# Two z banks and three y banks instead of three and two, with new lists of the work beside the expert loop

## The chip, the cores and the metric

The kernel runs on all 8 cores of one Trainium2 chip. Each core takes 8 of the 64 batch elements; the cores exchange nothing. The metric is device time in microseconds of the slowest core.

## What is computed

Each batch element has 128 tokens of width 128. Four residual layers follow each other, each fed with a layer norm of the running x:

```python
x = x + gnn0(ln(x), adj)      # agg = adj @ h; h' = (1+eps) h + agg; relu(h' W1 + b1) W2 + b2, hidden 256
x = x + moe0(ln(x))           # top 2 of 8 experts, weight 1 each; gelu(h W1[e] + b1[e]) W2[e] + b2[e], hidden 256
x = x + gnn1(ln(x))           # two graph convolutions in each of five groups of the tokens 0 to 24, fused by weights
x = x + moe1(ln(x))           # top 2 of 8 experts with softmax weights, hidden 128, residual on the normed tokens
```

The third layer changes only tokens 0 to 24 of every element; the other 103 tokens pass it as they are.

## The kernel before

A "block" is one batch element, 128 tokens by 128 features. The expert layers are one loop over 48 steps `i`. Steps 0 to 23 are layer 0: three groups of 2, 4 and 2 blocks, 8 experts each, with two hidden halves. Steps 24 to 39 are layer 1 on the tokens that the third layer leaves alone, two packs of 3 blocks, 8 experts each. Steps 40 to 47 are layer 1 on the core tokens of all elements, packed into 2 blocks; they need the third layer to be finished.

TensorE (PE) does `z_mm(i, c)`, three matmuls (high and low parts) of up to 512 columns into one of the `Z_RING` PSUM banks of z. ScalarE (ACT) does `gelu` from that bank into one of 8 buffers `hid`. Two steps later (`LAG = 2`) PE does `y_mm(i - 2, part)`, 128 by 128 matmuls into one of the `Y_RING` banks of y. VectorE (DVE) does `acc`, which multiplies each block of y by the token's expert weight and adds it to the output (L534, one instruction for each block, about a third of a microsecond). So a z bank is free again when gelu has read it (`gelu_done`), a y bank when both halves of `acc` have (`acc_done`). PSUM has eight banks: three for z, two for y, and `pa`, `pb`, `pc` for all the rest.

"All the rest" are the steps beside the loop, and their place is written out by hand in one list for each engine: `PE_PLACES`, `ACT_PLACES`, `DVE_PLACES`, `POOL_PLACES`. An entry `(step, n, i, part)` says that the engine issues this step in iteration `i`, at place `part` of 0 to 3; `-1` is ahead of the loop. In an iteration PE runs z (first half), place 0, first half of y(i-2), place 1, z (second half, layer 0 only), place 2, second half of y(i-2), place 3. DVE runs first half of acc(i-3), places 0 and 1, second half of acc(i-3), places 2 and 3. The engines run their lists in order and wait on semaphores. GpSimd (POOL) has only a plain sequence.

The steps that matter below. Ahead of and early in the loop, for a group `n` of blocks: `stats0`, `norm0` (layer norm; POOL computes the power for rstd, and under the name `norm0` adds a bias to x), `eye`, `agg0`, `hid0`, `hid0_end`, `x1` (first layer), then `stats1`, `norm1`, `xt0` (transpose; ACT copies the high part, DVE the rest), `score0`, `rows0`, `b2mix0`, `b2add0` (routing and the second bias). `split` cuts a piece of expert weights into two parts, on ACT and DVE. `warm` (`keep_warm`, L943) are matmuls on zeros into y bank 1; their numbers stand in `WARM = (14, 10, 4, 5, 4, 6, 6, 6)`. For layer 1 there are `stats3`, `norm3`, `xt1`, `score1`, `rows1`, `b2mix1`, `b2add1` for each pack. The third layer is `stats2`, `norm2`, `agg1`, `hid1`, `supp_t`, `supp`, `conv`, `fuse`, `x3c`; after it come `stats4`, `norm4`, `xt2`, `score2`, `rows2`, `b2mix2`, `b2add2` for the last eight steps.

SyncE issues all loads at the start in one queue, and at fixed points of the loop small copies inside SBUF and the stores.

Of the kernel before, what the change touches and what calls it, by code (L numbers as in the profile page):

```python
# [44 lines left out]
L1_END = [GROUPS * E + (m + 1) * E for m in range(PACKS)]  # L45
BLOCKS = ([g for g in SIZES], [TAKERS] * PACKS, [PACKS])
LAG = 2
Z_RING = 3
HID_RING = 8
Y_RING = 2  # L50
T = 512

PIECE = 512
# [16 lines left out]


PE_PLACES = [
    ("warm", 0, -1, 0), ("agg0", 0, -1, 0), ("warm", 1, -1, 0), ("hid0", 0, -1, 0), ("hid0_end", 0, -1, 0),
    ("warm", 2, -1, 0), ("warm", 3, -1, 0), ("x1", 0, -1, 0), ("agg0", 1, -1, 0), ("warm", 4, -1, 0),
# [7 lines left out]
    ("supp_t", 0, 33, 2), ("supp", 0, 34, 2), ("conv", 0, 35, 0), ("fuse", 0, 36, 1), ("xt2", 0, 39, 0),  # L82
    ("score2", 0, 39, 3), ("rows2", 0, 42, 0), ("b2mix2", 0, 42, 1),
]
ACT_PLACES = [
# [7 lines left out]
]  # L93
DVE_PLACES = [
# [4 lines left out]
    ("split", 2, -1, 0), ("split", 3, 1, 3), ("xt0", 1, 3, 0), ("block", 0, 4, 1), ("score0", 1, 4, 2),  # L99
    ("x1", 2, 6, 1), ("b2add0", 0, 7, 3), ("split", 4, 8, 1), ("stats1", 2, 8, 2), ("norm1", 2, 9, 1),  # L100
    ("block_scale", 0, 10, 3), ("xt0", 2, 11, 2), ("score0", 2, 12, 3), ("b2add0", 1, 14, 0),
    ("block_turn", 0, 16, 0), ("fuse_w", 0, 17, 0), ("stats3", 0, 18, 3), ("fuse_end", 0, 19, 3), ("norm3", 0, 20, 3),
# [5 lines left out]
]  # L108


def spread(places):
# [4 lines left out]


POOL_PLACES = [
# [5 lines left out]
]  # L124
# [30 lines left out]
def part_blocks(g, part):  # L155
    return range(part * (g // 2), g if part else g // 2)
# [6 lines left out]
def program(nc, a, outs):  # L163
    ctx = ExitStack()
    with ctx:
# [3 lines left out]
        def psum(name):  # L169
            return ctx.enter_context(nc.psum_tensor(name, [P, T], F32))  # L170
# [99 lines left out]

        z = [psum(f"z{n}") for n in range(Z_RING)]
        y = [psum(f"y{n}") for n in range(Y_RING)]
        pa = psum("pa")
# [104 lines left out]
        def _(act):  # L378
# [3 lines left out]
            def gelu(i, c):  # L382
# [3 lines left out]
                if q >= HID_RING:  # L386
                    act.wait_ge(s["y_done"], CHUNKS[q - HID_RING][0] + 1)
                bias = e1_b1[:, e:e + 1] if kind else e0_b1[:, e * HALVES + c:e * HALVES + c + 1]
                nc.scalar.activation(hid[:, q % HID_RING, 0:w], z[q % Z_RING][:, 0:w], ACT.Gelu, bias=bias)\  # L389
                    .then_inc(s["gelu_done"], 1)  # L390
# [122 lines left out]
        def _(dve):  # L513
# [3 lines left out]
            def acc(i, part):  # L517
# [12 lines left out]
                for j in part_blocks(g, part):  # L530
                    b = groups[kind][n].start + j

                    def add(to, rows):
                        return V.scalar_tensor_tensor(out=to, in0=y[i % Y_RING][rows, j * P:(j + 1) * P],  # L534
                                                      scalar=weights_of[kind][rows, b, e:e + 1], in1=src[rows, b, :],
                                                      op0=ALU.mult, op1=ALU.add)
# [218 lines left out]
        def _(pe):  # L755
# [4 lines left out]
            def z_mm(i, c):  # L760
# [6 lines left out]
                if done > split_seen[0]:  # L767
                    pe.wait_ge(s["w_lo_done"], done)
                    split_seen[0] = done
                if q >= Z_RING:  # L770
                    pe.wait_ge(s["gelu_done"], q - Z_RING + 1)
                at, cols = groups[kind][n], slice(chunk * P, (chunk + 1) * P)
                span = slice(at.start * P, at.stop * P)
                dst = z[q % Z_RING][:, 0:w]
                mm(dst, w_hi[:, cols], xt_hi[kind][:, span], start=True, stop=False)  # L775
# [3 lines left out]
            def y_mm(i, part):  # L779
# [3 lines left out]
                if part == 0:  # L783
# [5 lines left out]
                    pe.wait_ge(s["gelu_done"], FIRST_CHUNK[i] + halves)  # L789
                    if i >= Y_RING:  # L790
                        pe.wait_ge(s["acc_done"], 2 * (i - Y_RING + 1))
                for j in part_blocks(g, part):
                    for c in range(halves):
                        chunk = e * HALVES + c if kind == 0 else 2 * E + e
                        q = FIRST_CHUNK[i] + c
                        piece, at = W1_PIECES + chunk * P // PIECE, chunk * P % PIECE
                        last = mm(y[i % Y_RING][:, j * P:(j + 1) * P], hid[:, q % HID_RING, j * P:(j + 1) * P],  # L797
                                  stage[:, piece, at:at + P], start=(c == 0), stop=(c == halves - 1))
# [274 lines left out]
```

## Time and profile before

| | us |
|---|---|
| median of 3 runs (131.78 to 132.7) | 132.5 |
| the profiled execution, slowest core | 132.35 |
| its span from first to last instruction, core 7 | 130.0 |
| the spans of the eight cores | 128.2 to 130.0 |
| PE busy, core 7 | 119.5 |
| DVE busy, core 7 | 89.4 |

The profiled execution's own time is 2.35 us above its span. A row of the timeline gives start, length, engine, line, operation and tiles; rows of one kind in a row are merged (x8). Matmuls overlap in the pipeline, so what one group of matmuls takes is read from its start to the start of the next one. In brackets stands the idle time of the engine ahead of the row and what ended it.

### The profile page before, as it was taken

The numbers are of one execution on the slowest core, as the hardware profiler recorded it, in microseconds if no ns is written. First come the engines' busy times: TensorE is split into PE (matmuls) and PEld (weight loads), VectorE is DVE, ScalarE is ACT, GpSimd is POOL, SyncE is SP. The second block draws the span as 40 slices with busy tenths as digits, with TensorE's granted clock in tenths as the row PEclk, the third lists the DMA queues.
The fourth block names the chain that finished last, engine by engine and source line by source line (L and its number), as shares of the span: only waits on it lengthen the run. The fifth ranks groups of instructions, "written<-read, shape, count | busy, mean of one in ns | idle before, by whom it ended". The sixth has DMA issues, their size and how long they took to land.

```text
span 130.0 us, 2492 instructions; the slowest of 8 cores (128.2 to 130.0 us)
## 1 busy us (share of the span) xinstructions
PE 119.5 (92%) x853; PEld 105.5 (81%) x853; DVE 89.4 (69%) x364; ACT 53.2 (41%) x106; POOL 19.8 (15%) x29
## 2 busy tenths in 40 slices
PE   6493899999999999999999999999999999997991
PEld 4282549997996899999999799977899799886880
DVE  0627766999656553835366999879998448899772
ACT  4033243774743654444435346441532054334240
POOL 2306700500002200000003230402420000222000
PEclk9999779999999999999999999999999999999999
DMA  5899999600000000000000000000000001000101
GB/s 116 131 285 301 306 324 329 222 21 0 0 5 0 3 8 16 5 0 0 0 0 8 4 20 8 0 0 8 5 3 0 0 19 47 0 0 0 61 5 40
DMA packets 4563, 7.47 MB, mean 57 GB/s; under 512 B 530, under 2 KB 2600, under 8 KB 4424
## 3 DMA queue, kind: packets, MB, share of 16 engines
q1 hardware_dynamic: 4408, 7.23, 19.3%
q8 instruction: 7, 0.11, 0.4%
q10 hardware_dynamic: 144, 0.10, 0.3%
q14 instruction: 4, 0.03, 0.1%
HBM read 6.59 MB, written 0.52 MB: 55 GB/s over the span
## 4 chain that ended last, share of the span: by engine, by line
PE 77%; DVE 10%; issue 6%; DMA 2%; POOL 2%; ACT 1%; DVEq 0%; POOLq 0%
PE y L797 31%; PE z L775 8%; PE z L777 8%; PE z L776 8%; DVE out_r L534 3%; PE pc L909 2%; DMA x_in<-in_x 2%; POOL rstd L470 2%; PE pb L820 2%; PE pc L820 2%; PE pc L827 2%; PE y L943 2%; DVE stats L576 1%; PE pa L868 1%; DVE normed L587 1%
## 5 line engine op out<-in xcount | busy, mean ns | idle before, releaser
L797 PE MATMUL y<-stage,hid 128*128 128x128 f32 x384 | 56.0, 277 | 1.4 <-DVE out_r L534 1.2
L389 ACT ACTIVATE hid<-z,tiny 128x256 f32<-128x256 f32 (+2 forms) x72 | 38.6, 544 | 40.3 <-PE z L777 40.3
L797 PEld LDWEIGHTS y<-stage,hid 128*128 128x128 f32 x384 | 50.6, 191 | 5.2 <-issue 3.6
L775 PE MATMUL z<-xt_hi,w_hi 128*128 128x256 f32 (+2 forms) x72 | 28.9, 402 | 0.0
L534 DVE SCALAR_TENSOR_TENSOR x<-y,chosen,x 128x128 f32<-128x128 f32 x58 | 17.7, 345 | 14.6 <-PE y L797 14.4
L777 PE MATMUL z<-xt_hi,w_lo 128*128 128x256 f32 (+2 forms) x72 | 23.0, 320 | 0.0
L776 PE MATMUL z<-xt_lo,w_hi 128*128 128x256 f32 (+2 forms) x72 | 22.9, 318 | 0.0
L470 POOL TENSOR_TENSOR rstd<-var_eps,pow_half 128x2 f32<-128x2 f32 (+3 forms) x11 | 9.1, 824 | 57.1 <-DVE var_eps L581 57.0
L534 DVE SCALAR_TENSOR_TENSOR out_r<-y,share,out_r 128x128 f32<-128x128 f32 x48 | 13.6, 343 | 3.8 <-PE y L797 3.3
L775 PEld LDWEIGHTS z<-xt_hi,w_hi 128*128 128x128 f32 x72 | 13.8, 191 | 1.7 <-issue 0.9
L777 PEld LDWEIGHTS z<-xt_hi,w_lo 128*128 128x128 f32 x72 | 13.6, 188 | 0.7
L776 PEld LDWEIGHTS z<-xt_lo,w_hi 128*128 128x128 f32 x72 | 13.8, 192 | 0.0
L943 PE MATMUL y<-warm 128*128 128x256 bf16 x55 | 8.8, 315 | 1.1 <-DVE warm L745 1.1
L943 PEld LDWEIGHTS y<-warm 128*128 128x128 bf16 x55 | 5.8, 111 | 3.2 <-DVE warm L745 1.1
L534 DVE SCALAR_TENSOR_TENSOR out_c<-y,share,out_c 128x128 f32<-128x128 f32 x16 | 4.9, 346 | 1.3 <-PE y L797 1.0
L576 DVE BATCH_NORM_STATS2 stats<-x_in 128x6 f32<-128x128 f32 x8 | 1.8, 282 | 5.0 <-DMA x_in<-in_x 5.0
L503 POOL TENSOR_TENSOR fw<-pow_base,fw 128x5 f32<-128x5 f32 x1 | 1.2, 1166 | 25.7 <-DVE fw L720 25.7
L380 ACT ACTIVATE w_hi<-stage 128x512 fp32r<-128x512 f32 x6 | 3.8, 626 | 2.5 <-DMA stage<-in_e_w 2.5
L713 DVE TENSOR_TENSOR w_lo<-stage,w_hi 128x512 fp32r<-128x512 f32 x6 | 4.0, 685 | 0.0
L489 POOL TENSOR_TENSOR power<-pow_base,exponent 128x3 f32<-128x3 f32 (+1 forms) x3 | 2.4, 805 | 8.7 <-DVE exponent L637 8.7
L587 DVE TENSOR_SCALAR normed<-x_in,mean_var,rstd 128x128 f32<-128x128 f32 x8 | 2.7, 390 | 1.4 <-POOL rstd L470 1.4
L810 PE MATMUL pc<-adj,normed 128*128 128x128 f32 x8 | 1.2, 288 | 2.6 <-DVE normed L587 2.6
(170 smaller groups left out, 139.2 us busy)
## 6 DMA issues: line engine op xcount, KB each, us to landing
stage<-in_e_w SPq DMA_DIRECT2D x12, 256.0 KB, 8.5
late_in<-in_late SPq DMA_DIRECT2D x1, 1408.0 KB, 13.6
out_rest<-out_r SPq DMA_DIRECT2D x2, 192.0 KB, 1.9
gnn<-in_gnn SPq DMA_DIRECT2D x1, 320.0 KB, 6.0
x_in<-in_x SPq DMA_DIRECT2D x2, 128.0 KB, 5.4
adj<-in_adj SPq DMA_DIRECT2D x2, 128.0 KB, 5.1
x_in<-in_x SPq DMA_DIRECT2D x1, 256.0 KB, 6.6
adj<-in_adj SPq DMA_DIRECT2D x1, 256.0 KB, 7.1
```

The lines of the kernel that those rows point to most:

```text
L380: return nc.scalar.activation(dst, src, ACT.Copy)
L389: nc.scalar.activation(hid[:, q % HID_RING, 0:w], z[q % Z_RING][:, 0:w], ACT.Gelu, bias=bias)\
L470: nc.gpsimd.tensor_tensor(rstd[k][:, at], var_eps[k][:, at], pow_half[:, 0:at.stop - at.start], ALU.pow)\
L534: return V.scalar_tensor_tensor(out=to, in0=y[i % Y_RING][rows, j * P:(j + 1) * P], scalar=weights_of[kind][rows, b, e:e + 1], in1=src[row ...
L587: last = V.tensor_scalar(normed[k][:, b, :], src[:, b, :], mean_var[k][:, b, 0:1], rstd[k][:, b:b + 1], ALU.subtract, ALU.mult)
L713: V.tensor_tensor(w_lo[:, at], stage[:, i, :], w_hi[:, at].bitcast(F32), ALU.subtract)\
L775: mm(dst, w_hi[:, cols], xt_hi[kind][:, span], start=True, stop=False)
L776: mm(dst, w_hi[:, cols], xt_lo[kind][:, span], start=False, stop=False)
L777: mm(dst, w_lo[:, cols], xt_hi[kind][:, span], start=False, stop=True).then_inc(s["z_ready"], 1)
L797: last = mm(y[i % Y_RING][:, j * P:(j + 1) * P], hid[:, q % HID_RING, j * P:(j + 1) * P], stage[:, piece, at:at + P], start=(c == 0), stop ...
L820: mm(hid0_bank(n, c)[:, 0:g], g0_w1[:, c * P:(c + 1) * P], agg0_t[:, 0:g], start=True, stop=True)\
L943: mm(y[1][:, 0:2 * P], warm[:, 0:P], warm[:, :], start=True, stop=True)
```

## The change

`Z_RING` goes from 3 to 2 and `Y_RING` from 2 to 3. PE then waits, for z of chunk q, for gelu of chunk q-2 instead of q-3, and for y of step i, for the accumulation of step i-3 instead of i-2. The warm-up matmuls write y bank 1 as before. All four lists get a new order. No operation is added, removed or changed in size; `LAG`, `HID_RING` and `WARM` stay. The entries that the prediction speaks of:

```diff
-Z_RING = 3
+Z_RING = 2
-Y_RING = 2
+Y_RING = 3
 PE_PLACES
-    ("warm", 0, -1, 0), ("agg0", 0, -1, 0), ("warm", 1, -1, 0), ("hid0", 0, -1, 0), ("hid0_end", 0, -1, 0),
-    ("warm", 2, -1, 0), ("warm", 3, -1, 0), ("x1", 0, -1, 0), ("agg0", 1, -1, 0), ("warm", 4, -1, 0),
-    ("hid0", 1, -1, 0), ("hid0_end", 1, -1, 0), ("warm", 5, -1, 0), ("xt0", 0, -1, 0), ("x1", 1, -1, 0),
-    ("score0", 0, 0, 2), ("warm", 6, 0, 3), ("warm", 7, 1, 3), ("agg0", 2, 2, 1), ("rows0", 0, 2, 2),
+    ("warm", 0, -1, 0), ("warm", 1, -1, 0), ("agg0", 0, -1, 0), ("warm", 2, -1, 0), ("hid0", 0, -1, 0),
+    ("hid0_end", 0, -1, 0), ("warm", 3, -1, 0), ("x1", 0, -1, 0), ("warm", 4, -1, 0), ("warm", 5, -1, 0),
+    ("warm", 6, -1, 0), ("agg0", 1, -1, 0), ("warm", 7, -1, 0), ("hid0", 1, -1, 0), ("xt0", 0, -1, 0),
+    ("hid0_end", 1, -1, 0), ("score0", 0, 0, 1), ("x1", 1, 0, 2), ("agg0", 2, 1, 3), ("rows0", 0, 2, 0),
...
-    ("xt1", 0, 21, 1), ("score1", 0, 22, 3), ("xt1", 1, 29, 0), ("score1", 1, 31, 0), ("agg1", 0, 31, 3),
-    ("b2mix1", 1, 33, 1), ("supp_t", 0, 33, 2), ("supp", 0, 34, 2), ("conv", 0, 35, 0), ("fuse", 0, 36, 1),
-    ("xt2", 0, 39, 0), ("score2", 0, 39, 3), ("rows2", 0, 42, 0), ("b2mix2", 0, 42, 1),
+    ("xt1", 0, 20, 3), ("score1", 0, 21, 3), ("xt1", 1, 29, 1), ("score1", 1, 30, 3), ("agg1", 0, 31, 0),
+    ("supp_t", 0, 33, 1), ("supp", 0, 34, 0), ("b2mix1", 1, 34, 1), ("conv", 0, 34, 1), ("fuse", 0, 35, 3),
+    ("xt2", 0, 38, 3), ("score2", 0, 39, 3), ("rows2", 0, 42, 2), ("b2mix2", 0, 43, 0),
 DVE_PLACES
-    ("score1", 0, 23, 2), ("norm2", 0, 30, 2), ("norm2", 1, 31, 3), ("score1", 1, 31, 3),
-    ("hid1", 0, 33, 0), ("hid1", 1, 33, 1), ("b2add1", 1, 34, 3), ("conv", 0, 35, 3), ("x3c", 0, 36, 2),
+    ("score1", 0, 22, 0), ("norm2", 0, 23, 2), ("norm2", 1, 29, 0), ("score1", 1, 30, 1),
+    ("hid1", 0, 31, 2), ("hid1", 1, 31, 3), ("b2add1", 1, 34, 1), ("conv", 0, 34, 2), ("x3c", 0, 36, 2),
 POOL_PLACES
-    ("stats0", 0, -1, 0), ("stats0", 1, -1, 0), ("norm0", 0, -1, 0), ("norm0", 1, -1, 0), ("stats0", 2, -1, 0),
-    ("stats1", 0, -1, 0),
+    ("stats0", 0, -1, 0), ("norm0", 0, -1, 0), ("stats0", 1, -1, 0), ("norm0", 1, -1, 0), ("stats1", 0, -1, 0),
+    ("stats0", 2, -1, 0),
```

On DVE `norm1` of group 0 is now issued ahead of `stats0` of group 2 and right behind `split` 0, and on ACT the copy `xt0` of group 0 stands ahead of both `hid0` of group 1.

## Rows read from the trace of the kernel before

**Rows 1.** Spans and granted clock by core (us, mean TensorE clock).
```profile
core 0: 128.5 us, clock 1.000
...
core 5: 129.4 us, clock 0.999
...
core 7: 130.0 us, clock 0.987
```

**Rows 2.** The page of core 7: busy time, and the clock in 40 slices.
```profile
PE 119.5 (92%) x853; PEld 105.5 (81%) x853; DVE 89.4 (69%) x364; ACT 53.2 (41%) x106; POOL 19.8 (15%) x29
...
PEclk9999779999999999999999999999999999999999
...
L389 ACT ACTIVATE hid<-z,tiny 128x256 f32<-128x256 f32 (+2 forms) x72 | 38.6, 544 | 40.3 <-PE z L777 40.3
```

**Rows 3.** Timeline of PE on core 0, 15 to 24 us.
```profile
15.13 1.12 PE L820 MATMUL pc<-agg_t,gnn 128*128 128x512 f32 x2 [0.25 <-ACT agg_t L380]
16.09 1.02 PE L820 MATMUL pb<-agg_t,gnn 128*128 128x512 f32 x2
16.95 0.82 PE L943 MATMUL y<-warm 128*128 128x256 bf16 x6
17.60 0.38 PE L840 MATMUL pa<-tiny,normed 128*128 128x128 f32 x2
17.95 2.05 PE L827 MATMUL pc<-gnn,hid_t 128*128 128x128 f32 x16
19.76 0.36 PE L775 MATMUL z<-xt_hi,w_hi 128*128 128x256 f32 x1
...
20.92 0.83 PE L943 MATMUL y<-warm 128*128 128x256 bf16 x6
21.50 0.37 PE L775 MATMUL z<-xt_hi,w_hi 128*128 128x256 f32 x1
...
22.30 0.83 PE L943 MATMUL y<-warm 128*128 128x256 bf16 x6
23.33 0.61 PE L797 MATMUL y<-stage,hid 128*128 128x128 f32 x4
```

**Rows 4.** Timeline of POOL on core 0, 14 to 16 us.
```profile
14.68 0.70 POOL L470 TENSOR_TENSOR rstd<-var_eps,pow_half 128x2 f32<-128x2 f32 x1
15.56 0.70 POOL L470 TENSOR_TENSOR rstd<-var_eps,pow_half 128x2 f32<-128x2 f32 x1 [0.17 <-DVE var_eps L581]
```

**Rows 5.** Timeline of DVE on core 0, 16 us.
```profile
16.30 0.60 DVE L587 TENSOR_SCALAR normed<-x,mean_var,rstd 128x128 f32<-128x128 f32 x2 [0.82 <-POOL rstd L470]
```

**Rows 6.** Timeline of PE on core 7, hidden layer of group 1 and loop start.
```profile
15.23 2.08 PE L820 MATMUL pc<-agg_t,gnn 128*128 128x512 f32 x2
...
21.25 0.36 PE L775 MATMUL z<-xt_hi,w_hi 128*128 128x256 f32 x1
```

**Rows 7.** Timeline of DVE on core 7, 80 to 128 us.
```profile
80.94 0.20 DVE L631 TENSOR_REDUCE score<-pa 128x24 f32<-128x48 f32 x1
...
101.19 0.38 DVE L701 TENSOR_SCALAR hid<-hid 128x424 f32<-128x424 f32 x1
...
108.35 0.69 DVE L705 TENSOR_TENSOR conv<-pc,late_in 128x512 f32<-128x512 f32 x1 [0.40 <-PE pc L922]
...
121.18 0.42 DVE L558 TENSOR_TENSOR out_c<-pb,out_c 128x256 f32<-128x256 f32 x1 [0.56 <-PE pb L868]
...
127.18 0.61 DVE L534 SCALAR_TENSOR_TENSOR out_c<-y,share,out_c 128x128 f32<-128x128 f32 x2 [0.20 <-PE y L797]
```

**Rows 8.** Windows, core 7: length, busy PE, PEld, DVE, ACT, POOL, clock, DMA.
```profile
64.89:102.08 37.19, 36.81 (x275) 33.34 (x273) 32.13 (x137) 15.07 (x33) 7.67 (x9) 1.00 0.02 5
...
108.35:121.60 13.25, 11.88 (x87) 10.52 (x86) 11.54 (x50) 4.17 (x9) 2.13 (x3) 1.00 0.01 3
```

**Rows 9.** Timeline of PE on core 7, 101 to 120 us.
```profile
101.25 0.91 PE L868 MATMUL pa<-b_diag,rows_t 24*128 24x384 f32 x2
102.08 2.67 PE L909 MATMUL pc<-hid,late_in 128*128 128x200 f32 x20
...
119.98 0.46 PE L797 MATMUL y<-stage,hid 128*128 128x128 f32 x2 [0.59 <-DVE out_r L534]
```

More of the change, by code:

```diff
@@ L72 @@
 PE_PLACES = [
-    ("warm", 0, -1, 0), ("agg0", 0, -1, 0), ("warm", 1, -1, 0), ("hid0", 0, -1, 0), ("hid0_end", 0, -1, 0),
-    ("warm", 2, -1, 0), ("warm", 3, -1, 0), ("x1", 0, -1, 0), ("agg0", 1, -1, 0), ("warm", 4, -1, 0),
[7 rows of a table removed]
-    ("supp_t", 0, 33, 2), ("supp", 0, 34, 2), ("conv", 0, 35, 0), ("fuse", 0, 36, 1), ("xt2", 0, 39, 0),
-    ("score2", 0, 39, 3), ("rows2", 0, 42, 0), ("b2mix2", 0, 42, 1),
+    ("warm", 0, -1, 0), ("warm", 1, -1, 0), ("agg0", 0, -1, 0), ("warm", 2, -1, 0), ("hid0", 0, -1, 0),
+    ("hid0_end", 0, -1, 0), ("warm", 3, -1, 0), ("x1", 0, -1, 0), ("warm", 4, -1, 0), ("warm", 5, -1, 0),
[7 rows of a table added]
+    ("supp", 0, 34, 0), ("b2mix1", 1, 34, 1), ("conv", 0, 34, 1), ("fuse", 0, 35, 3), ("xt2", 0, 38, 3),
+    ("score2", 0, 39, 3), ("rows2", 0, 42, 2), ("b2mix2", 0, 43, 0),
 ]
 ACT_PLACES = [
[7 rows of a table removed]
[7 rows of a table added]
 ]
 DVE_PLACES = [
[4 rows of a table removed]
[L99 to L102, printed above, removed]
[5 rows of a table removed]
[13 rows of a table added]
 ]
```

50 rows, old and new, of tables (ACT_PLACES, DVE_PLACES, PE_PLACES, POOL_PLACES) are left out of this document.

## The prediction, made before the changed kernel was run

> **What bounds the kernel now.** I read the cores first, then the page's busy times, then PE's and DVE's timelines from both ends of the span, and last the windows of two stretches.
>
> The cores [rows 1]: they do the same work, and yet the spans go from 128.2 to 130.0 us. The reader is to see that the slowest, core 7, is 1.5 us behind core 0. That difference arises before the loop. Core 0 begins the hidden layer of group 1 at 15.13 and the loop at 19.76 [rows 3]; core 7 begins the same at 15.23 and 21.25 [rows 6], as its clock is at 7 tenths (a mix of the 1.2 and the 2.4 GHz level) in the slices from 13 to 19.5 us [rows 2]. From the loop's start to the end the two cores need the same 108.7 us (128.5 - 19.76 and 130.0 - 21.25). So I work out the prologue on core 0 and the rest on core 7.
>
> The page [rows 2]: PE is busy for 119.5 us (92%), DVE for 89.4, ACT for 53.2. PE is the bound on average, but not everywhere. In the first window, from step 16 to the start of `supp_t` (64.89 to 102.08), PE is busy for 36.81 of 37.19 us and DVE for 32.13. In the second, from `conv` to `b2add2` (108.35 to 121.60), both are near full: 11.88 and 11.54 us of 13.25 [rows 8]. DVE's busy time there is a chain of short dependent instructions with gaps between them, so 11.54 of 13.25 is almost a full engine. It is the stretch in which PE and DVE alternate, and in which a y bank comes free late: at 119.98 PE has waited 0.59 us for an accumulation [rows 9].
>
> **The change part by part.** No instruction goes or comes. Time can come only from idle time, and from work that PE does today while it has nothing useful, and would do elsewhere.
>
> *Prologue.* Before, PE runs `hid0_end` 1 at 16.09, six warm matmuls at 16.95 (0.65 to the next start), the transpose, `x1` 1 at 17.95 (1.81), and only then z(0) at 19.76; twelve more warm matmuls stand inside the loop, at 20.92 (0.58) and 22.30 (I take the same) [rows 3]. y(0) starts at 23.33. In the new list all of these but six stand ahead of `agg0` 1, in a time when PE waits for the layer norm of group 1 anyway, and the last six behind it, while ACT copies. `x1` 1 moves behind z(0). What z(0) needs is then only `xt0` 0. Its chain: the power for `norm1` 0 takes POOL's turn at 14.68 instead of the one at 15.56 [rows 4], 0.88 earlier, so the norm starts at 16.30 - 0.88 = 15.42 and ends at 16.02 [rows 5]. PE transposes from 16.05 to 16.40 (0.35, as from 17.60 to 17.95), then `hid0_end` (0.86, 16.09 to 16.95) until 17.26; meanwhile ACT and DVE need about 0.4 us each for the two copies of 256 columns (an estimate from the 0.47 to 0.6 us of wider operations in rows 2 and 5). The loop starts at about 17.3. Then PE has, in the new order: two z of step 0 and two of step 1 (0.40 each, half of 21.50 to 22.30), one of step 2, together 2.0; `score0` 0 (0.36, what is left of 19.76 to 20.92 after two z); `x1` 1, 1.81; `agg0` 2 and `rows0` 0, about 0.5 (an estimate: half of the eight blocks' worth of small matmuls in `x1`). That is 4.7, so y(0) is at 22.0, or 22.2 with a gap at each handover, against 23.33, and `agg0` 2 and `rows0` 0 (0.5) are already done, which before still lie ahead. **Gain: 1.1 + 0.5 = 1.6 us.** As a check: 18 warm matmuls leave the path of PE, 0.65 + 0.58 + 0.58 = 1.8 us. Both say the same; I take 1.65. The cover of this gain is DMA: weight pieces must have landed for `split` 1 and y(0) some 1 to 2 us earlier; before, neither PE nor DVE waits for a piece at this point.
>
> *Steps 16 to 33.* PE's own work between 64.89 and 102.08 sums to about 35 us, so about 1.4 us are small waits and 0.84 is `b2mix1` 1 (101.25 to 102.08 is 0.83) [rows 9], which now stands behind `supp_t`. What sets the new time is DVE: `supp_t` needs `hid1`, and before, `hid1` ends at 101.19 + 0.38 = 101.57, from the start of `score1` 0 at 80.94 [rows 7]. In the new order `score1` 0 follows PE's place (21, 3) instead of (22, 3). By the places it can start 13.3 us after step 16 (an estimate: two steps of 2.5 us, four of 1.6, `block_tok`, `xt1`, `score1` with 1.9), at 78.2 in the old clock, 2.7 earlier; but then stand in front of `hid1`: two scores (2.9 each, some 14 dependent instructions of about 0.2 us, as the first at 80.94), acc of steps 19 to 28 (22 blocks at 0.28, a little under half of the 0.61 for two, and four that are cut in two at 0.37, together 7.7), the statistics and norms of pack 1 and of both third layer halves (4.1), both second biases (1.0), `split` 5 (0.7), one xt copy (0.5), two `hid1` (2.05, each one of 0.6 and one of 0.38): about 22 us. Terms without a row here are estimates by size from the rows of 128 to 512 columns (0.4 to 0.7 us). So `hid1` ends at 100.3 and `supp_t` starts at 100.35 instead of 102.08. **Gain: 1.7 us.** In this tally PE is at `supp_t` 0.8 us before `hid1` is done: the early move of `score1` 1 puts 2.9 us of DVE between the y of step 27 and 28, and it is the third y bank that lets PE go on past it. With two banks PE would stop there.
>
> *`supp_t` to `conv`.* Before, `conv` on DVE starts 6.27 us after `supp_t` (108.35 - 102.08) [rows 7, 9]. In the new order this takes in `b2mix1` 1 (0.83), but `conv` stands half a step earlier on PE; the tally gives 6.3. **0.**
>
> *`conv` to `b2add2`.* 13.25 us with DVE at 11.54 [rows 8]. The new order has one more acc (0.87) here, and loses the two waits of 0.56 and about 0.5 us, the first at 121.18 [rows 7] as `rows2` no longer stands ahead of a y that waits for a bank. **-0.2 (a loss).**
>
> *The last eight steps.* Before, from 121.60 to 127.79 is 6.19 us, because y(40) came late (119.98, after 0.59 of waiting [rows 9]) and PE then sets the pace. With a third bank and y(40) ahead of `rows2`, PE is two steps ahead, and DVE sets the pace: 8 steps of 0.61 [rows 7] are 4.9. **Gain: 6.19 - 4.9 = 1.3 us.**
>
> *The z bank.* z of chunk q now waits for gelu of chunk q-2. gelu takes 544 ns on average [rows 2]. Between two z that share a bank PE does one other z and two y halves: at least 0.40 + 2 x 0.36 = 1.1 us (0.36 is an estimate: four y matmuls of the last steps, from 1.6 us for a step of two blocks). So gelu alone has twice the time it needs; with an ACT copy of up to 0.63 us in front of it, it has none to spare. I take 0; the bound above is in the rivals.
>
> *Sum.* 1.65 + 1.7 + 0 - 0.2 + 1.3 = 4.45 us. A tally by hand leaves out gaps at handovers (0.17 in [rows 4]); I take 0.6 back, by choice. 3.85 us off 132.35, the profiled execution's own time, is **128.5 us**; the median of the runs shown lies only 0.15 above that execution.
>
> **The rivals.**
>
> *Only the bank counts* (chance 0.15): the prologue's gain is given back, since a core's time there is set by DMA and clock. For it speaks that core 5 with its clock at 0.999 is 0.9 us behind core 0 [rows 1], and the slowest core counts. Then 132.35 - (1.7 - 0.2 + 1.3 - 0.6 x 2.8/4.45) = 129.9.
>
> *Clock* (0.06). The warm matmuls leave the loop, and PE has new short waits near 16 and 17 us. Core 7 shows the price: in the stretch from 15.2 to the loop it took 6.02 us instead of 4.63 [rows 3, 6]. If two such stretches fell on the slowest core, the prologue's gain would be -1.2 instead of 1.65: 131.3. Against it: more warm matmuls stand ahead of `agg0` 1, where PE was idle. The Trainium skill ("TensorE: Matmul & The Clock Gate", Part 1) says that the low clock is the default and activity lifts it; by that rule the filled gap speaks for a higher clock on core 7, and rows 2 agree in so far as the low slices follow an idle stretch of PE.
>
> *No difference* (0.10). DVE holds everything: the acc that PE gets ahead of must be done anyway, 89.4 us of DVE, and the stall at `supp_t` is 2 us instead of 0.8, as the statistics of the copied tokens wait for DMA. The second and last term fall away, the first is half: 131.5 to 132.5.
>
> *Slower* (0.07): the z ring. If the 1.1 us between two z that share a bank is short by 0.08 us on each of the 72 chunks (copies on ACT ahead of gelu, and two handovers), it costs 5.8 us, more than the sum: 132.35 - 3.85 + 5.8 = 134.3. It decides from 0.055 us for each chunk. Against it: ACT is busy 41% of the time, and in steps of four blocks the distance is above 2 us.
>
> **How the numbers follow.** All terms: 0.62, 128.5, its own range 127.3 to 129.5 (the hop allowance between 0 and double, and the prologue by 0.5). With the rivals the range that leaves out 2 in 10 is 127.2 to 130.9. About 1% (1.3 us) is what a measurement of this kernel can tell. Faster by more than that: 0.62 + 0.15 + half of the clock case + a little of the third, 0.82. Within: 0.11. Slower: 0.07.
>
> **What would show it.** On core 0 of the new profile the loop's first z starts near 17.3 us, y(0) near 22.2. `supp_t` starts about 3.4 us earlier than before on an undisturbed core, with PE idle just ahead of it for `hid1`. No wait of PE for out_r or out_c in the last eight steps, and their DVE rows follow each other without idle time. Waits of PE for gelu ahead of z stay under 0.5 us in all. If the loop starts after 19 us, or PE waits for gelu by more than 2 us in all, the prediction is wrong there.

## The result and the profile after

The changed kernel takes 127.16 us (median of 4 runs, 126.69 to 128.14) beside 132.6 us for the kernel before (131.78 to 133.19). The ratio is 0.9603, 95% interval 0.952 to 0.9686: 4% or 5.3 us faster. Forecast were 128.5 us and 3.85 us. The forecast range began at 127.2 us, so the median lies at its very edge, and below the 127.3 us at which the range of "all terms" began. The profiled execution is the fastest of the four, 126.69 us, with a span of 124.2.

The cores, then the page of the slowest core, which is now core 3 (busy times, clock in 40 slices, two groups):

```profile
core 0: 123.9 us, clock 0.996
...
core 3: 124.2 us, clock 0.999
...
core 7: 124.1 us, clock 1.000
```

```profile
PE 117.2 (94%) x853; PEld 105.0 (85%) x853; DVE 88.6 (71%) x364; ACT 52.9 (43%) x106; POOL 20.3 (16%) x29
...
PEclk9999999999999999999999999999999999999999
...
L389 ACT ACTIVATE hid<-z,tiny 128x256 f32<-128x256 f32 (+2 forms) x72 | 39.0, 544 | 44.3 <-PE z L777 44.1
L797 PE MATMUL y<-stage,hid 128*128 128x128 f32 x384 | 55.5, 276 | 0.0
```

Against [rows 1] core 0 is 4.6 us shorter and core 7 is 5.9 us shorter (130.0 to 124.1). The slices at 7 tenths of [rows 2] are gone. The work is the same (853 matmuls, and gelu takes 544 ns as before). PE's y matmuls have no idle time in front of them any more (0.0; on core 7 of the kernel before it was 1.4 us).

Timeline of PE on core 0, from the aggregation of group 1 to the first y, then core 7, whose rows answer to [rows 6]:

```profile
10.88 1.91 PE L943 MATMUL y<-warm 128*128 128x256 bf16 x16
13.06 1.16 PE L810 MATMUL pc<-adj,normed 128*128 128x128 f32 x8 [0.27 <-DVE normed L587]
14.06 0.82 PE L943 MATMUL y<-warm 128*128 128x256 bf16 x6
14.91 1.12 PE L820 MATMUL pc<-agg_t,gnn 128*128 128x512 f32 x2
16.23 0.44 PE L840 MATMUL pa<-tiny,normed 128*128 128x128 f32 x2 [0.20 <-DVE normed L587]
16.50 1.02 PE L820 MATMUL pb<-agg_t,gnn 128*128 128x512 f32 x2
17.60 0.39 PE L775 MATMUL z<-xt_hi,w_hi 128*128 128x256 f32 x1
...
22.36 0.61 PE L797 MATMUL y<-stage,hid 128*128 128x128 f32 x4
```

```profile
13.17 1.16 PE L810 MATMUL pc<-adj,normed 128*128 128x128 f32 x8 [0.86 <-DVE normed L587]
...
17.70 0.39 PE L775 MATMUL z<-xt_hi,w_hi 128*128 128x256 f32 x1
```

The warm matmuls now stand where PE waited, and the first z comes 4.54 us after the first matmul of `agg0` 1 (17.60 - 13.06). In the kernel before it came 6.48 us after it (13.28 to 19.76 on core 0). Now it is 4.53 or 4.54 us on every core. Before it was 6.37 to 6.48 on seven cores and 7.87 on core 7 (13.38 to 21.25). So core 7 won 3.3 us here where core 0 won 1.9.

One gain lies ahead of this stretch. DVE's layer norm of group 1, core 0, before (with POOL's bias beside it) and after:

```profile
11.66 0.72 POOL L477 TENSOR_TENSOR x_in<-x_in,gnn 128x256 f32<-128x256 f32 x1
11.72 1.51 DVE L587 TENSOR_SCALAR normed<-x_in,mean_var,rstd 128x128 f32<-128x128 f32 x4 [0.82 <-POOL rstd L470]
```

```profile
11.89 1.12 DVE L587 TENSOR_SCALAR normed<-x_in,mean_var,rstd 128x128 f32<-128x128 f32 x4 [0.91 <-POOL rstd L470]
```

The four instructions take 1.51 or 1.52 us on every core of the kernel before, and the first of them 0.74 on core 0 instead of 0.34, while POOL adds the bias of group 0 beside it. The new POOL list has that bias at 8.22, and they take 1.11 or 1.12 on every core. From the start of the statistics of group 1 to `agg0` 1 it is 4.22 or 4.23 us on five cores (4.35 on core 4, 3.80 on cores 6 and 7), where before it was 4.61 to 4.63 on seven and 4.75 on core 1.

POOL and DVE at the start of the chain of `xt0` 0 (these answer to [rows 4] and [rows 5]), core 0:

```profile
14.46 1.07 POOL L470 TENSOR_TENSOR rstd<-var_eps,pow_half 128x2 f32<-128x2 f32 x1
```

```profile
14.30 0.68 DVE L713 TENSOR_TENSOR w_lo<-stage,w_hi 128x512 fp32r<-128x512 f32 x1
15.57 0.60 DVE L587 TENSOR_SCALAR normed<-x,mean_var,rstd 128x128 f32<-128x128 f32 x2 [0.59 <-POOL rstd L470]
```

Before `supp_t`, core 0, PE and then DVE (these answer to [rows 9] and [rows 7]):

```profile
96.72 0.38 PE L797 MATMUL y<-stage,hid 128*128 128x128 f32 x2
97.23 2.67 PE L909 MATMUL pc<-hid,late_in 128*128 128x200 f32 x20
```

```profile
96.79 0.38 DVE L701 TENSOR_SCALAR hid<-hid 128x424 f32<-128x424 f32 x1
...
103.66 0.68 DVE L705 TENSOR_TENSOR conv<-pc,late_in 128x512 f32<-128x512 f32 x1
...
116.24 0.42 DVE L558 TENSOR_TENSOR out_c<-pb,out_c 128x256 f32<-128x256 f32 x1
116.70 2.39 DVE L534 SCALAR_TENSOR_TENSOR out_c<-y,share,out_c 128x128 f32<-128x128 f32 x8
119.28 0.61 DVE L534 SCALAR_TENSOR_TENSOR out_c<-y,share,out_c 128x128 f32<-128x128 f32 x2 [0.19 <-PE y L797]
120.08 1.64 DVE L534 SCALAR_TENSOR_TENSOR out_c<-y,share,out_c 128x128 f32<-128x128 f32 x6 [0.19 <-PE y L797]
```

`supp_t` (97.23) starts right behind `hid1` (96.79 + 0.38). It comes 0.51 us after the two y matmuls ahead of it, which need 0.22 (three take 0.33 from 47.73 to 48.06), so PE waits 0.29 us; the view of the waits has it at the weight load of `supp_t`, 0.3 us for `hid`. In the last eight steps DVE runs almost without idle time, and PE waits for no bank. The waits of PE on core 0, in us in all, count and longest, are short, and neither a y for an accumulation nor a z for gelu is among them. The longest are:

```profile
PE y L943 <- DVE warm L745: 1.1, 1, 1.1
PE pa L820 <- DMA gnn<-in_gnn: 0.7, 1, 0.7
PE pa L840 <- DVE normed L587: 0.4, 2, 0.2
```

Core 0 of the kernels, each stretch between starts of the same instruction in the timelines (the last one to the end of the last accumulation), in us. E1, E4, E5, E9, E10 and E3 are the experiments below.

| kernel | loop start | y(0) | y(0) to z(16) | z(16) to `supp_t` | `supp_t` to `b2add2` | `b2add2` to the end |
|---|---|---|---|---|---|---|
| before | 19.76 | 23.33 | 40.06 | 37.20 | 19.09 | 6.61 |
| after | 17.60 | 22.36 | 39.19 | 35.68 | 19.01 | 5.48 |
| E1, old orders, banks of after | 20.74 | 24.31 | 40.07 | 37.73 | 18.31 | 6.06 |
| E4, new early orders, banks of after | 17.40 | 22.16 | 39.20 | 37.71 | 18.31 | 6.07 |
| E5, new late orders, banks of after | 19.70 | 23.26 | 40.07 | 36.43 | 19.01 | 5.49 |
| E9, as E4, banks of before | 16.74 | 21.40 | 39.36 | 37.79 | 19.10 | 6.62 |
| E10, as E5, banks of before | 19.68 | 23.25 | 40.08 | 45.63 | 20.26 | 7.41 |
| E3, all new orders, banks of before | 19.14 | 23.80 | 39.36 | 45.93 | 20.20 | 7.43 |

From before to after, the gains on core 0 are 0.97 + 0.87 = 1.84 us up to z(16), 1.52 in the next stretch, 0.08 and 1.13 in the last two: 4.57 us. The absolute start of a loop also moves with the time at which x of group 1 lands (`agg0` 1 starts anywhere from 12.04 to 13.37 on the eight cores of after), so the stretches are what compares well. On core 0 the 1.84 us are 0.38 ahead of `agg0` 1 and 1.62 behind it, less 0.16 by which the statistics of group 1 started later (8.83 against 8.67).

### The profile page after: what moved, and what is told of

Same layout as the page of the kernel before. It is cut to its first block, busy times and chain, and to the rows that moved or that the text cites. A ratio compares the mean times of both kernels' runs of the same rounds, so it can differ in the third digit from the quotient of the medians.

```text
span 124.2 us, 2492 instructions; the slowest of 8 cores (122.9 to 124.2 us)
## 1 busy us (share of the span) xinstructions
PE 117.2 (94%) x853; PEld 105.0 (85%) x853; DVE 88.6 (71%) x364; ACT 52.9 (43%) x106; POOL 20.3 (16%) x29
## 4 chain that ended last, share of the span: by engine, by line
PE 66%; DVE 19%; DMA 6%; issue 3%; POOL 2%; SPq 1%; DVEq 0%; ACT 0%
PE y L797 28%; PE z L775 8%; PE z L777 8%; PE z L776 7%; DMA x_in<-in_x 6%; DVE out_r L534 4%; PE pc L909 2%; POOL rstd L470 2%; DVE stats L576 2%; DVE normed L587 2%; PE pc L827 1%; PE pa L868 1%; PE pb L868 1%; DVE x L534 1%; DVE mean_var L579 1%
## 5 line engine op out<-in xcount | busy, mean ns | idle before, releaser
L534 DVE SCALAR_TENSOR_TENSOR x<-y,chosen,x 128x128 f32<-128x128 f32 x58 | 17.3, 344 | 5.9 <-PE y L797 5.7
L477 POOL TENSOR_TENSOR x_in<-x_in,gnn 128x256 f32<-128x256 f32 (+1 forms) x3 | 3.1, 1039 | 3.2 <-DMA gnn<-in_gnn 1.9
L579 DVE BATCH_NORM_AGGREGATE mean_var<-stats 128x2 f32<-128x6 f32 x26 | 3.0, 163 | 0.4
## 6 DMA issues: line engine op xcount, KB each, us to landing
late_in<-in_late SPq DMA_DIRECT2D x1, 1408.0 KB, 12.6
```

The source lines that it names most:

```text
L579: V.bn_aggr(mean_var[k][:, b, :], stats[k][:, b, :]).then_inc(ln[k]["moments"], 1)
```

## The experiments

**Banks and orders apart.** E1 has the banks alone, E2 takes the third z bank away and adds nothing, E3 has the orders alone.

```diff
 # e1_banks_only: kernel before
-Z_RING = 3
-Y_RING = 2
+Z_RING = 2
+Y_RING = 3
 # e2_no_third_z: kernel before
-Z_RING = 3
+Z_RING = 2
 # e3_orders_only: changed kernel
-Z_RING = 2
-Y_RING = 3
+Z_RING = 3
+Y_RING = 2
-DVE_PLACES: ("x1", 2, 6, 1)
+DVE_PLACES: ("x1", 2, 6, 2)
```

> The kernel before with two z and three y banks, and all lists as before. Theory (the bank lets PE pass DVE's late accumulations, but only lists that use it pay in full): of PE's waits for a y bank (0.5 us near step 26, 0.4 near step 38, 0.6 to 0.8 at step 40, 0.5 in the tail) 1.0 to 1.5 us go: 131.0 to 131.5 against 132.5. Rival A, the bank alone is the whole late gain of 2.7 us: 129.8. Rival B, the lists do everything: 132.5. Rival C, the missing z bank costs something of its own: over 133.

> The kernel before with two z banks and still two y banks; one bank of PSUM lies idle, lists as before. Theory: the third z bank carries nothing; 132.1 as before (131.6 to 132.6). With banks only at 131.82, the third y bank under the old lists is then worth 0.3. Rival: the third z bank is worth 0.5 us or more under the old lists and hides as much gain of the third y bank: 132.7 or more.

> The new lists with three z and two y banks as before; one entry is moved (DVE takes x1 of group 2 half a step later), as two y banks would lock up otherwise. Theory: the early gain stays (1.85 us on core 0), the late gain of 2.7 us is mostly lost, as PE stops for a y bank while DVE is at score1 of pack 1 and at score2: 129.3 to 130.5, with waits of PE for out_r of over 1 us in the late steps. Rival B, the lists do everything: 127.2. Rival A, the bank is the whole late gain: 129.9 and PE's waits for a bank as large as before.

E1: 131.82 us beside 132.1, ratio 0.9962 (0.9926 to 0.9997). E2: 132.98 beside 132.58, 1.0049 (1.0006 to 1.0093). E3: 143.47 beside 132.1, 1.0854 (1.0798 to 1.091). Waits of PE on core 0, first E1, then E3:

```profile
PE z L775 <- ACT hid L389: 0.4, 1, 0.4
```

```profile
PE y L797 <- DVE out_r L534: 6.4, 5, 2.5
PE y L797 <- DVE x L534: 2.4, 2, 1.3
...
PE y L797 <- DVE x_core L534: 1.2, 1, 1.2
```

With the old orders the swap of a bank is worth 0.38%, or 0.5 us. By the table it gives 0.78 and 0.55 us in the last two stretches and costs 0.53 in the one before. E2 splits the swap: the third z bank is worth 0.65 us (0.49% of 132.6), where I had expected nothing, and the third y bank 1.15 us (0.87%); by the intervals each of the two is uncertain by some 0.6 to 0.7 us. "Only the bank counts" is out. But the orders alone make the kernel 11 us slower: my theory, that the bank is needed only in the last eight steps and at one score, had it lose 2 to 3 us against the changed kernel, and it loses 16.6 (12.5% of 132.6). The waits are those of y for a bank, the longest 2.5 us.

**Early and late orders apart.** E4 takes the new places for the work of layers 1 and 2 (`agg0` to `b2mix0`, the splits but the last, warm, block, and also `fuse_w`) and the old ones for the rest. E5 is the mirror of it. Both have two z banks and three y banks.

```diff
 # e4_early_lists, entries picked from PE_PLACES of the changed kernel, and so on in the other lists
-    ("xt1", 0, 20, 3), ("score1", 0, 21, 3),
+    ("xt1", 0, 21, 1), ("score1", 0, 22, 3),
...
-    ("supp_t", 0, 33, 1), ("b2mix1", 1, 34, 1),
+    ("b2mix1", 1, 33, 1), ("supp_t", 0, 33, 2),
 # e5_late_lists, PE_PLACES of the kernel before: the same pairs of lines the other way
```

> Two z and three y banks, the new order for all steps of the first two layers, the old one for the third and fourth. Theory: the early lists' 1.85 us on each core, some clock on the slowest core (0 to 1.4), and 1.0 to 1.5 from the bank: 128.3 to 129.6; on core 0 the loop starts at 17.6 and supp_t is some 35.5 to 37 us after step 16. Rival, the early gain needs the late lists behind it (DVE gives it back): no better than banks only, 131 to 131.5.

> Two z and three y banks, the old order for all steps of the first two layers, the new one for the third and fourth: the other half of the pair. Theory: 2.7 us less than before, 129.8 (129.3 to 130.3), with the loop start at 19.8 on core 0 as before, and supp_t 35.7 us after step 16. Early and late lists add up: (before - banks only) + (banks only - early) + (banks only - late) gives the whole change within 0.7 us. Rival, late lists alone gain under 1 us beyond the bank since PE's own work then bounds: over 130.7.

E4: 128.85 us, 0.9744 (0.9684 to 0.9805). E5: 130.02 us, 0.9843 (0.9772 to 0.9913). The parts add up: the banks 0.38%, the early orders another 2.18, the late ones another 1.19, together 3.75% of the 3.97% of the whole. In the table each gain stays mostly in its own stretch. E4 has the short 39.20 and the long 37.71, E5 the long 40.07 and the short 36.43. Not quite, though: from z(16) to `supp_t` the new late orders win 1.30 us behind the old early ones (37.73 to 36.43) and 2.03 behind the new ones (37.71 to 35.68).

**Which order needs the bank.** E9 and E10 are E4 and E5 with the banks of before.

```diff
 # e9_early_two_y: e4 (and DVE "x1" 2 at 6, 2); e10_late_two_y: e5
-Z_RING = 2
-Y_RING = 3
+Z_RING = 3
+Y_RING = 2
```

> New order for the first two layers, old for the third and fourth, with three z and two y banks (DVE takes x1 of group 2 half a step later, as two y banks would lock up otherwise). Beside the early lists with three y banks (128.85) it gives what the bank is worth in layers 1 and 2. Theory, from the run with all new lists and two y banks, whose waits of PE for x and x_core on core 0 sum to 3.6 us: 131.5 to 133, so that the early lists gain nothing without the bank. Rival (the early lists' gain lies before the first accumulation and needs no bank): 128.5 to 129.5.

> Old order for the first two layers, new for the third and fourth, with three z and two y banks. Beside the late lists with three y banks (130.0) it gives what the bank is worth in layers 3 and 4. Theory: the waits of PE for out_r in the run with all new lists and two y banks sum to 6.4 us on core 0, and they let its clock fall in some slices: 137 to 140. Rival (those waits came from the early lists' shift): under 133.

E9: 130.38 us beside 131.79, 0.9889 (0.9841 to 0.9938), between my theory (131.5 to 133) and the rival (128.5 to 129.5). E10: 144.26, 1.0965 (1.0883 to 1.1046), above the 137 to 140 expected. So the swap of a bank is worth 1.9 us under the new early and old late orders (1.45% of 131.8), and 14.8 us under the new late ones (11.2%). E9's first two stretches are as short as E4's within 0.2 us, so on core 0 the early orders don't use the bank. What E9 loses against E4 in the table lies in the late stretches, 0.79 and 0.55 us, as it does between E1 and before. It is the late orders that need it, and here is how, in E10: PE and then DVE on core 0, and last the clock by slice on core 0 and on core 2, the slowest.

```profile
97.36 0.91 PE L797 MATMUL y<-stage,hid 128*128 128x128 f32 x6 [1.32 <-DVE out_r L534]
102.80 0.91 PE L797 MATMUL y<-stage,hid 128*128 128x128 f32 x6 [2.46 <-DVE out_r L534]
```

```profile
98.87 0.21 DVE L631 TENSOR_REDUCE score<-pa 128x24 f32<-128x48 f32 x1 [1.40 <-PE pa L853]
...
101.94 0.18 DVE L663 TENSOR_TENSOR share<-picked,per_total 128x24 f32<-128x24 f32 x1
102.05 1.38 DVE L534 SCALAR_TENSOR_TENSOR out_r<-y,share,out_r 128x128 f32<-128x128 f32 x5
```

```profile
PEclk9999999999999999999999999999999999999599
PEclk9999999999999999999999999999965589999999
```

Each engine waits for the other in turn. PE's `score1` matmul stands behind a y that waits for a bank, DVE waits 1.40 us for that matmul, and its `score1` chain (98.87 to 102.05) stands ahead of the accumulation that would free the bank, so PE waits 2.46 us. With three banks PE has a y to run in that time. On core 0 PE waits 10.1 us for y banks in all (6.4, 2.5 and 1.2) against 0.3 in E5. The y and z matmuls of core 0 take 2.8 us more in sum, part of it in one slice near the end where its granted clock is at 5 tenths. Waits and matmuls together are 12.6 us, against 12.4 that E10 ends later than E5 on core 0 (136.63 and 124.26). On core 2 the clock falls right behind the same waits (three slices at 6, 5 and 5 tenths), on core 0 it doesn't.

**The other side of the swap.** How far the z ring is from being the bound: the changed kernel with one z bank and four y banks.

```diff
 # e8_one_z: changed kernel
-Z_RING = 2
-Y_RING = 3
+Z_RING = 1
+Y_RING = 4
```

> The changed lists with one z bank and four y banks. Theory (two z banks are enough since 1.1 us of other PE work lie between two z that share one; with one bank only one y half, 0.36 us, lies between them, against 0.48 of gelu and two handovers): about 0.25 to 0.3 us on each of the 32 chunks of two blocks and the last 8, 0.1 on the 16 of three blocks: 10 to 14 us more, 137 to 141. Rival: the fourth y bank gives something back, under 135. Second rival: waits lower the clock too, over 143.

143.36 us, 1.0856 (1.0776 to 1.0937), 16.6 us more than the changed kernel, at a clock of 0.998 or more on every core. So the clock rival that I had set beside it is out, and the loss was underrated (137 to 141 us expected): it is 16.6 / 72 = 0.23 us for each chunk. On core 0, groups by line and then the waits of PE's weight loads:

```profile
L775 PE MATMUL z<-xt_hi,w_hi 128*128 128x256 f32 (+2 forms) x72 | 29.9, 416 | 6.7 <-ACT hid L389 4.5
```

```profile
PEld z L775 <- ACT hid L389: 11.3, 29, 0.8
```

PE's own idle time ahead of z is 6.7 us, and the rest shows at the weight load, which waits for gelu too, so that the matmuls behind it stretch: z to z in the full steps is 1.74 us (50.02 to 51.76) beside 1.59 in the changed kernel (51.48 to 53.07). One bank makes the ring the bound, two don't.

**The warm matmuls.** The prediction checked its prologue term with 18 warm matmuls that leave PE's path. E6 takes the last twelve out of the kernel before. E7 takes the last four groups (22 matmuls) out of the changed kernel, where they lie ahead of `agg0` 1 and behind it. E12 adds to E6 that DVE does `score0` 0 ahead of `stats1` 1.

```diff
 # e6_no_warm_in_loop and e12_score_first: kernel before
-WARM = (14, 10, 4, 5, 4, 6, 6, 6)
+WARM = (14, 10, 4, 5, 4, 6, 0, 0)
 # e12_score_first besides, DVE_PLACES
-("stats1", 1, -1, 0), ("score0", 0, -1, 0),
+("score0", 0, -1, 0), ("stats1", 1, -1, 0),
 # e7_no_fillers: changed kernel
-WARM = (14, 10, 4, 5, 4, 6, 6, 6)
+WARM = (14, 10, 4, 5, 0, 0, 0, 0)
```

> The kernel before, with WARM (14, 10, 4, 5, 4, 6, 0, 0): the twelve warm matmuls inside the loop are left out (they compute nothing that is used). Theory: they stand on PE's path, 2 times 0.58 us, and PE is never short of real work there: 1.0 to 1.2 us less, 131.0. Rival: they only fill a wait for a weight piece or for DVE, 132.1; or the clock falls without them and it is slower, over 133.

> The kernel before without the twelve warm matmuls in the loop (they compute nothing that is used) and with one entry moved: on DVE score0 of group 0 stands ahead of stats1 of group 1. Beside the same kernel with the old DVE order (132.46, where PE waits 0.86 us for the chosen experts at rows0). Theory (DVE is what bounds this stretch, and a single move only shifts the wait): the wait at rows0 goes, but norm1 of group 1 is 1 to 2 us later and PE waits about 1 us ahead of xt0 of group 1: no gain, 132.0 to 132.8. Rival (the wait at rows0 was all that the warm matmuls filled): 131.3 to 131.7.

> The changed kernel with WARM (14, 10, 4, 5, 0, 0, 0, 0): the 22 warm matmuls around agg0 of group 1 are left out (they compute nothing that is used). Theory (they keep the clock up where the slowest core lost 1.4 us before): on most cores nothing changes, but some cores show slices of low clock near 13 to 20 us, and the slowest core is 0.5 to 1.5 us later, 127.7 to 128.7. Rival (PE idle there costs nothing, the clock is chance): 127.2.

E6: 132.46 us beside 132.58, 1.0006 (0.9968 to 1.0045), where 131.0 was expected. E12: 134.31 beside 131.46, 1.0203 (1.0144 to 1.0261), slower than the 132.0 to 132.8 expected. PE on core 1 of E6, then PE and DVE on core 2 of E12:

```profile
24.14 0.28 PE L859 MATMUL pa<-tiny,chosen 128*16 128x128 f32 x1 [0.86 <-DVE chosen L648]
```

```profile
27.49 0.66 PE L840 MATMUL pc<-tiny,normed 128*128 128x128 f32 x4 [2.38 <-DVE normed L587]
```

```profile
25.93 1.50 DVE L587 TENSOR_SCALAR normed<-x,mean_var,rstd 128x128 f32<-128x128 f32 x4 [1.12 <-POOL rstd L470]
```

The matmuls cost nothing where they stood: without them PE waits for `chosen` of `score0` 0 instead. That wait goes when DVE does the score first, and then `norm1` 1 is late and PE waits 2.38 us for it at `xt0` 1, in place 3 of the loop. The new orders move that transpose to place 6 along with the score, which E12 doesn't. So the early gain comes from several places moved together; no run separates them further.

E7: 129.64 us, 0.9803 (0.9751 to 0.9855), which is 2.0% or 2.6 us more than the changed kernel, where 127.7 to 128.7 was expected. It takes away the matmuls in the gap and the six behind `agg0` 1 together, so it doesn't say which of them count. Its mean clock is 0.969 to 0.982 on all eight cores. PE on core 0, and the clock by slice on core 4, the slowest:

```profile
14.00 2.07 PE L810 MATMUL pc<-adj,normed 128*128 128x128 f32 x8 [2.83 <-DVE normed L587]
16.76 2.08 PE L820 MATMUL pc<-agg_t,gnn 128*128 128x512 f32 x2 [0.69 <-ACT agg_t L380]
```

```profile
PEclk9999855999999999999999999999999999999999
```

The same eight matmuls take 2.07 us here and 1.16 in the changed kernel, and the two of 512 columns 2.08 instead of 1.12: the 1.2 GHz level, after PE stood idle for 2.83 us. The eight still take 1.16 on cores 1 and 2 and between 1.21 and 1.86 on the other five, but the two of 512 columns take 2.07 or 2.08 on all eight cores, where PE had stood idle for 2.12 to 3.65 us ahead of `agg0` 1. The kernel before had one such core, core 7:

```profile
13.38 1.16 PE L810 MATMUL pc<-adj,normed 128*128 128x128 f32 x8 [2.59 <-DVE normed L587]
```

Its two of 512 columns took 2.08 us [rows 6]. Its other cores had stood idle for at most 1.74 us there and took 1.12 or 1.13; in the changed kernel no core has more than 1.33. From `agg0` 1 to the loop the eight cores need 5.28 to 6.19 us instead of 4.54. The Trainium skill ("TensorE: Matmul & The Clock Gate", Part 1) has the low clock as the default that activity lifts, which these rows bear out.

**What is left in the prologue.** `agg0` 1 still waits for the norm of group 1. E11 loads x of group 1 ahead of `gnn0` and lets POOL do the power of its norm first.

```diff
 # e11_x_first: changed kernel, SP; POOL_PLACES has ("stats0", 1) ahead of ("norm0", 0)
             load_group(0)
+            sp.dma_start(x_in[:, gs(1), :].rearrange("p (q b) d -> p q (b d)", q=2),
+                         a["x"][1:3].rearrange("q p d -> p q d")).then_inc(x_loaded[1], 16)
             sp.dma_start(gnn0[:, :], a["gnn0"]).then_inc(s["gnn0_loaded"], 16)
-            load_group(1)
+            sp.dma_start(adj[:, gs(1), :].rearrange("p (q b) d -> p q (b d)", q=2),
+                         a["adj"][1:3].rearrange("q p d -> p q d")).then_inc(adj_loaded[1], 16)
```

> The changed kernel with the x of group 1 loaded ahead of the weights of the first layer and of adj of group 1, and POOL's power for group 1 ahead of the bias of group 0. Theory (the layer norm of group 1, whose statistics start at 8.8 us when x lands, sets agg0 of group 1 and all behind it): x lands up to 1 us earlier, all later work moves with it, 126.3 to 126.9 against 127.2. Rival A (adj, which lands later, or the clock takes it back): 127.2. Rival B (the weights of the first layer then land late and hold x1 of group 0): slower, over 127.7.

126.78 us beside 131.79, 0.9608 (0.9559 to 0.9657), the ratio of the changed kernel; 126.3 to 126.9 was expected. `agg0` 1 to the first z is 4.02 us on every core instead of 4.54, but `agg0` 1 itself starts at 12.31 to 13.46 us, no earlier than in the changed kernel. Whether the half microsecond reaches the end can't be told from these runs.

## Why the prediction was right, and where its sizes were off

*Prologue, 1.65 us.* Right from `agg0` 1 on: there core 0 wins 1.62 us by z(16). The loop starts at 17.60 (17.3 forecast) and y(0) at 22.36 (22.2). One term was put at nothing: the 0.38 us ahead of `agg0` 1, from POOL's bias that no longer stands beside the norm of group 1 (read from the rows; no run moves the bias alone). The check by 18 warm matmuls was wrong, though it gave about the same number, and that was luck. The twelve in the loop filled a wait of PE for DVE, as E6 shows; what is left is `x1` 1, the norms and the scores being moved together, by elimination.

*The clock was held to be neutral, or a risk (0.06).* This is the term whose mechanism was left out. I worked out the prologue on core 0 and the rest on core 7, so core 7's 1.4 us of low clock stayed in the sum on both sides. After the change no core has it, and the slowest core gains 5.8 us of span where core 0 gains 4.6. It is not the luck of one execution that it went. Over 50 executions of the kernel before, 127 of 400 cores had a mean clock under 0.99; over the 18 of the changed kernel, E4, E9 and E11, which have the new early orders, it is 5 of 144; E1 and E5, with the old early orders, have 36 of 112. So the early orders are the cause. That it is the warm matmuls in PE's gap fits E7, where without them 2.6 us come back, but no run moves them alone. How much it gives is smaller than the profiled pair suggests: the slowest core ended 1.1 us behind the middle of the eight in those 50 executions and 0.7 in the four of the changed kernel, so some 0.4 us and not 1.3. The argument for it stood in the prediction, but only as one against a rival.

*Steps 16 to 33, 1.7 us.* Right: 1.52 measured on core 0, and `supp_t` starts 3.36 us earlier (3.4 forecast). The wait for `hid1` is about 0.3 us, not 0.8. PE's idle time hardly shows the gain, 0.39 us of this stretch before and 0.34 after; the waits of its weight loads do, 3.2 us before and 1.2 after. The first 0.84 us is `b2mix1` 1, which went behind `supp_t`. That the third bank lets PE go past the score is shown by E10 against E5. The price had been left open; it is 2.46 us at that place, and 14.8 us over the kernel.

*`supp_t` to `conv`, 0, and `conv` to `b2add2`, -0.2.* The first is 6.43 us against 6.3. The second is 12.58 us (103.66 to 116.24) against 12.82 before on core 0, a gain of 0.24 instead of a loss of 0.2.

*The last eight steps, 1.3 us.* Right: 1.13. E1 gives half of it with the bank alone (6.61 to 6.06), and E5 the rest by the order.

*The z bank, 0.* Right for the new orders: no z waits for gelu. Under the old orders it costs 0.65 us (E2), which the prediction did not ask. The distance is one bank: with another one less it is 16.6 us (E8).

*The 0.6 us taken back by choice.* This term was mis-sized: it wasn't needed. The sum of 4.45 stands against 4.57 on core 0. With it gone, and with the 1.3 us that core 7 won beyond core 0 (5.9 - 4.6), the steps give 132.35 - 4.45 - 1.3 = 126.6 us, and the profiled execution took 126.69. That they agree so closely is luck, as this execution is the fastest of four. Against the median of 127.16 the same working with 0.4 us for the clock gives 127.5. The measurement itself allows 4.2 to 6.4 us of gain.

The rivals: "only the bank counts" and "no difference" fell with the ratio and with E1, "the z ring" with the waits view, "the clock" went the other way (its two stretches of 1.39 us take the prologue's 1.65 to -1.1, not to the -1.2 that stands there; its 131.3 is right).

## What to carry to other kernels

Buffers and order are one decision: giving a bank of z to y was worth 0.5 us under the old orders, 1.9 under the new early ones and 14.8 under the new late ones, and the new orders without it were 8.5% slower than the kernel before. Test neither alone, and look for a long dependent chain on the consumer between two releases of a bank. In this kernel twelve warm matmuls cost nothing where PE waited anyway, and taking out 22 around a long wait cost 2.6 us, so look at the clock of the slowest core, not of the best one. Look also at what POOL does beside a DVE chain that others wait for.

## What had not been expected of the hardware

The power on POOL ahead of `norm1` 0 took 1.07 us in the changed kernel, on all eight cores, and 0.70 us before. What differs is DVE beside it. Now it is the weight split of 14.30 (two inputs of 512 columns from SBUF, 0.68 us); before, it was statistics with one input. The norm started at 15.57; with 0.70 us it would have started near 15.2 (an estimate from 14.46 + 0.70 and the 0.04 us between the two rows). PE waited only 0.20 us for it (16.23), so little of this reaches the end.

It isn't enough that the two stand side by side. The first power of group 0 on core 0, with DVE's `adj` beside it (two SBUF inputs too), before and then after:

```profile
4.32 0.48 DVE L597 SCALAR_TENSOR_TENSOR adj<-tiny,eps_col,adj 128x256 f32<-128x256 f32 x1
4.38 0.99 POOL L470 TENSOR_TENSOR rstd<-var_eps,pow_half 128x2 f32<-128x2 f32 x1 [3.05 <-DVE var_eps L581]
```

```profile
4.58 0.70 POOL L470 TENSOR_TENSOR rstd<-var_eps,pow_half 128x2 f32<-128x2 f32 x1 [3.25 <-DVE var_eps L581]
4.63 0.48 DVE L597 SCALAR_TENSOR_TENSOR adj<-tiny,eps_col,adj 128x256 f32<-128x256 f32 x1
```

The power is long where the DVE instruction had started first, and it then ends 0.57 us after that instruction's end; where POOL started first it takes its 0.70. All profiles but that of E11 together have 100 powers of this size that started 0.06 to 0.17 us after the start of such a DVE instruction (`adj` or the weight split); they took 0.98 to 1.07 us and ended 0.55 to 0.58 after its end. Another 91 started ahead of it, or at most 0.04 us after its start, and took 0.69 to 0.71. The power of group 1 (128x4) is the same: 1.44 to 1.58 us on 14 of the 16 cores of the kernels before and after, where DVE's `adj` had started first, and 1.02 on cores 6 and 7 of after, where it hadn't. In E11 the power runs without it:

```profile
7.91 1.01 POOL L473 TENSOR_TENSOR rstd<-var_eps,pow_half 128x4 f32<-128x4 f32 x1 [2.68 <-DVE var_eps L584]
```

The Trainium skill ("GPSIMD Engine Reference", 1. Specifications) says that GPSIMD shares its SBUF interfaces with VectorE and contends with instructions that have two SBUF inputs, which agrees.

The other surprise is the clock's effect on short stretches, and that the same wait doesn't always bring it. In E7 idle time of 2.12 to 3.65 us ahead of `agg0` 1 was followed by matmuls at the 1.2 GHz level on all eight cores. In E10 waits of 1.33 and 2.48 us, some 5.4 us apart, were followed by three low slices on core 2, but waits of 1.32 and 2.46 us at the same place left core 0 at full clock until its slice at 128 to 132 us.
